# Causal attention with the value and output weights multiplied per head, head shares summed on VectorE; two helper steps of the expert blocks' end moved from GpSimd to VectorE

**Profile.** The page is one execution under the profiler, slowest core; times in us unless marked ns, Lnnn a source line. Parts: engine busy times, 40 slices in busy tenths (PEclk is TensorE's granted clock), DMA queues, the critical chain, the costliest instruction groups (busy, mean ns, idle before and its releaser), DMA issues.

```text
span 3960.6 us, 67966 instructions
## 1 busy us (share of the span) xinstructions
PE 3276.8 (83%) x24402; PEld 1895.5 (48%) x24402; DVE 2859.1 (72%) x8303; ACT 1944.0 (49%) x3667; POOL 850.0 (21%) x685
## 2 busy tenths in 40 slices
PE   4676766388898898987999999999579798898986
PEld 3665656122225243255776767777322225234255
DVE  4978888688885867624786867777689884876822
ACT  2322332068784765842333333333158674774842
POOL 2222222110110201001554545445210110200001
PEclk7777777699999999998999999999689999999998
DMA  3010110200010000000000000000200000010000
GB/s 62 1 33 0 33 33 1 62 17 20 1 32 6 15 23 1 2 1 33 1 1 1 1 1 1 1 1 1 62 17 15 7 30 8 5 32 1 2 1 22
DMA packets 65618, 58.12 MB, mean 15 GB/s; under 512 B 15040, under 2 KB 49152, under 8 KB 65280
## 3 DMA queue, kind: packets, MB, share of 16 engines
q1 hardware_dynamic: 65280, 53.78, 5.1%
HBM read 41.03 MB, written 12.19 MB: 13 GB/s over the span
## 4 chain that ended last, share of the span: by engine, by line
PE 57%; DVE 25%; ACT 6%; issue 5%; SPq 2%; DMA 2%; PEld 1%; POOL 1%; PEldq 0%; DVEq 0%; another core or an unknown queue 0%; ACTq 0%; POOLq 0%
DVE mpart L1182 10%; PE ps L1249 8%; PE ps L1610 6%; PE ps L1366 6%; PE ps L1377 5%; PE ps L1638 5%; PE ps L1237 5%; PE ps L1167 5%; DVE work L652 4%; DVE best L649 3%; PE ps L1624 3%; PE ps L1521 3%; ACT probs L1351 2%; PE ps L561 2%; PE ps L1525 1%
## 5 line engine op out<-in xcount | busy, mean ns | idle before, releaser
L1182 DVE TENSOR_REDUCE mpart<-ps 128x1 f32<-128x512 f32 x2048 | 1256.5, 679 | 193.1 <-PE ps L1167 180.0
L1351 ACT ACTIVATE probs<-ps 128x512 f32<-128x512 f32 x2048 | 1112.6, 597 | 442.5 <-PE ps L1237 397.7
L1249 PE MATMUL ps<-probs,v_aug 128*32 128x256 f32 x8192 | 667.8, 399 | 21.0 <-ACT attT L1343 11.6
L1167 PE MATMUL ps<-k_op,q_op 62*128 62x512 bf16 x2048 | 424.3, 411 | 169.6 <-DVE mpart L1182 131.9
L1237 PE MATMUL ps<-q_op,k_op 64*128 64x512 bf16 x2048 | 410.8, 398 | 86.7 <-SPq L150 40.8
L1666 ACT ACTIVATE c_p<-ps,c_shift 128x128 f32<-128x128 f32 (+7 forms) x256 | 190.3, 743 | 528.9 <-DVE c_shift L1710 528.9
L1415 DVE SCALAR_TENSOR_TENSOR src<-ps,wt,src 128x128 f32<-128x128 f32 x512 | 144.1, 344 | 418.7 <-PE ps L1377 418.7
L1237 PEld LDWEIGHTS ps<-q_op,k_op 64*128 64x128 bf16 x2048 | 99.0, 93 | 531.7 <-ACT probs L1351 401.8
L1756 POOL TENSOR_TENSOR c_p<-c_p,c_rec 128x128 f32<-128x128 f32 (+7 forms) x256 | 293.2, 1147 | 265.7 <-DVE c_rec L1717 265.0
L1249 PEld LDWEIGHTS ps<-probs,v_aug 128*32 128x32 f32 x8192 | 164.6, 109 | 313.8 <-issue 226.7
L1638 PEld LDWEIGHTS ps<-c_pT,c_v 128*128 128x128 f32 x2304 | 286.4, 192 | 56.9 <-issue 49.0
(11 more groups left out here) (233 smaller groups left out, 4692.5 us busy)
## 6 DMA issues: line engine op xcount, KB each, us to landing
q_op<-q_dram SPq DMA_DIRECT2D x384, 32.0 KB
v_win<-v_dram SPq DMA_DIRECT2D x32, 320.0 KB, 7.2
q_dram<-q_part SPq DMA_DIRECT2D x24, 256.0 KB, 2.1
k_op<-k_dram SPq DMA_DIRECT2D x64, 48.0 KB
v_dram<-v_tok SPq DMA_DIRECT2D x4, 512.0 KB, 3.6
f_w<-in_L_ffn_w SPq DMA_DIRECT2D x2, 1024.0 KB
k_op<-k_dram SPq DMA_DIRECT2D x64, 32.0 KB
q_op<-sh SPq DMA_DIRECT2D x128, 4.0 KB, 1.8
```

The source lines that it names most:

```text
L1167: pe.matmul(PS[:, MAX_AT + (i + r) % MAX_BANKS, :], q_op[rows, 2 * u + p, qt * P:(qt + 1) * P], k_op[rows, u, half * HALF:(half + 1) * HAL ...
L1182: dve.tensor_reduce(mpart[:, col:col + 1], PS[:, MAX_AT + (i + r) % MAX_BANKS, :], AX, ALU.max).then_inc(F["mxd"], 1)
L1249: ins = pe.matmul(PS[32 * h:32 * h + 32, 6, cols], v_aug[:, kt, u, :], probs[:, g % 2, h, cols], start=(kt == 0 and part == 0), stop=(kt = ...
L1351: act.activation(probs[:, g % 2, h, :], PS[:, i % SCORE_BANKS, :], ACT.Exp, scale=scale).then_inc(F["p"], 1)
```

**Old kernel.**

| | before |
|---|---|
| median of 3 runs | 3955.47 us (3943.3 to 3963.16) |
| profiled execution, span | 3962.56 us, 3960.6 us |
| TensorE matmul busy | 3276.8 us (83%) |
| TensorE weight load busy | 1895.5 us (48%) |
| VectorE busy | 2859.1 us (72%) |
| ScalarE busy | 1944.0 us (49%) |
| GpSimd busy | 850.0 us (21%) |
| chain that ended last, by engine | PE 57%, VectorE 25%, ScalarE 6%, issue 5% |

**Computes.**

```python
def _L0_attn_b_ref(x, w_aq, w_ak, w_av, w_ao):      # 8 heads of width 128, M = 128
    q = jnp.einsum('btm,mhd->bthd', x, w_aq)
    k = jnp.einsum('btm,mhd->bthd', x, w_ak)
    v = jnp.einsum('btm,mhd->bthd', x, w_av)
    q = _rope(q)
    k = _rope(k)
    s = jnp.einsum('bihd,bjhd->bhij', q, k) / D_HEAD
    ...
    p = jax.nn.softmax(s, axis=-1)
    o = jnp.einsum('bhij,bjhd->bihd', p, v)
    r = jnp.einsum('bihd,hdm->bim', o, w_ao)
    return r
...
    src = x + _gqa(x, qw, qb, kw, kb, vw, vb, ow, ob)   # expert block, 2 of 8 experts a token
    src = _rmsnorm(src, norm1_w)
    src = src + _moe(src, gate_w, w1, w2)
    return _rmsnorm(src, norm2_w)
```

**Modification.** Once, ahead of the causal stage's batches, TensorE transposes each head's value weights and multiplies them by its output weights (`c_wvo`), with ScalarE copying both results from PSUM. The value projection then uses `c_wvo`, so that what a head's weighing leaves in PSUM is already its share of the result, transposed. The 16 output multiplications of a batch, ScalarE's 16 copies to `c_oT` and VectorE's 16 additions to x are gone. VectorE instead adds each half of a head's result from PSUM to `c_rT` (16 operations a batch, the first two of them copies), at the start of the step that follows the weighing of tiles 3 and 7. At a batch's end TensorE transposes `c_rT` back (8 tiles) and VectorE adds it to x (2 operations). In the last batch's end of each expert block, the scaling by the root mean square and by the norm's weights, four GpSimd operations over 128x512, becomes eight VectorE operations over 128x128 that do both at once; the two GpSimd operations that break ties in the choice of experts become VectorE's.

```diff
-        def scaled_pool(pool):
+        def first_root_pool(pool):
             pool.wait_ge(F["ss"], NT)
             pool.tensor_scalar(rs[:, :], ss[:, :], 1.0 / P, RMS_EPS, ALU.mult, ALU.add).then_inc(F["sd"], 1)
             root_pool(pool, rs[:, :], F["sd"], 1).then_inc(F["rs"], 1)
+
+        def scaled_pool(pool):
             pool.wait_ge(F["rs"], 1)
...
-        def tied_pool(pool):
+        def tied(eng):
             tf, bf = ties[:, :, :].rearrange("p a b -> p (a b)"), beats[:, :, :].rearrange("p a b -> p (a b)")
-            pool.wait_ge(F["sel"], 2)
-            pool.tensor_tensor(tf, tf, lower[:, :], ALU.mult).then_inc(F["sel"], 1)
-            pool.wait_ge(F["sel"], 3)
-            pool.tensor_tensor(bf, bf, tf, ALU.add).then_inc(F["sel"], 1)
+            eng.wait_ge(F["sel"], 2)
+            eng.tensor_tensor(tf, tf, lower[:, :], ALU.mult).then_inc(F["sel"], 1)
+            eng.wait_ge(F["sel"], 3)
+            eng.tensor_tensor(bf, bf, tf, ALU.add).then_inc(F["sel"], 1)
...
+            elif kind == "scaled" and spare:
+                dve.wait_ge(F["rs"], 1)
+                for j in tiles:
+                    dve.scalar_tensor_tensor(src[:, j, :], src[:, j, :], rs[:, j:j + 1], f_n1[:, :], ALU.mult,
+                                             ALU.mult).then_inc(F["nrm"], 1)
+            elif kind == "tied" and spare:
+                tied(dve)
...
-        c_oT = csb("c_oT", [P, C_HEADS, T])
+        c_wvT = csb("c_wvT", [P, C_HEADS, P])
+        c_wvo = csb("c_wvo", [P, C_HEADS, P])
+        c_rT = csb("c_rT", [P, T])
...
-                    plan.append(("output", h - 1, i - 6) if h else None)
-            left = [C_HEADS - 3] if more else []
-            return plan, [("output", h, c) for h in left + [C_HEADS - 1] for c in range(2)]
-
-        def outputs_before(pieces_):
-            return sum(1 for piece in pieces_ if piece and piece[0] == "output")
...
+        def merged_tensor(pe):
+
+            for c in range(2):
+                pe.wait_ge(ln_zT, c + 1)
+                for h in range(4 * c, 4 * c + 4):
+                    ins = pe.transpose(PS[:, c, (h % 4) * P:(h % 4 + 1) * P], c_wv[:, h, :], ident[:, :])
+                ins.then_inc(C["wt"], 1)
+            for c in range(2):
+                pe.wait_ge(C["wtc"], c + 1)
+                for h in range(4 * c, 4 * c + 4):
+                    ins = pe.matmul(PS[:, c, (h % 4) * P:(h % 4 + 1) * P], c_wvT[:, h, :], c_wo[:, h, :], start=True,
+                                    stop=True)
+                ins.then_inc(C["vo"], 1)
+
+        def merged_scalar(act):
+            for c in range(2):
+                act.wait_ge(C["wt"], c + 1)
+                act.copy(c_wvT[:, 4 * c:4 * c + 4, :].rearrange("p a b -> p (a b)"), PS[:, c, :]).then_inc(C["wtc"], 1)
+            for c in range(2):
+                act.wait_ge(C["vo"], c + 1)
+                act.copy(c_wvo[:, 4 * c:4 * c + 4, :].rearrange("p a b -> p (a b)"), PS[:, c, :]).then_inc(C["voc"], 1)
...
-                    ins = pe.matmul(PS[:, bank, j * P:(j + 1) * P], zT[:, t0:t0 + P], c_wv[:, h, :], start=True, stop=True)
+                    ins = pe.matmul(PS[:, bank, j * P:(j + 1) * P], zT[:, t0:t0 + P], c_wvo[:, h, :], start=True, stop=True)
...
-            else:
-                pe.wait_ge(C["p"], NU)
+            piece_read(pe, before)
             if kind == "project":
                 if k + 1 == C_HEADS and c == 0:
                     pe.wait_ge(ln_zT, 2)
                 project_tensor(pe, (k + 1) % C_HEADS, c)
-            elif kind == "turn":
+            else:
                 for j in range(4 * c, 4 * c + 4):
                     pe.wait_ge(ln_z, j + 1)
                     ins = pe.transpose(PS[:, 7, (j % 4) * P:(j % 4 + 1) * P], z[:, j, :], ident[:, :])
                 ins.then_inc(ln_t, 1)
-            else:
-                pe.wait_ge(C["oc"], 2 * k + c + 1)
-                for j in range(4):
-                    t0 = (4 * c + j) * P
-                    ins = pe.matmul(PS[:, bank, j * P:(j + 1) * P], c_oT[:, k, t0:t0 + P], c_wo[:, k, :], start=True,
-                                    stop=True)
-                ins.then_inc(C["r"], 1)
-
+
+        def output_tensor(pe, c):
+            pe.wait_ge(C["acc"], 2 * C_HEADS - 1 + c)
+            pe.wait_ge(C["p"], NU)
+            for j in range(4):
+                t0 = (4 * c + j) * P
+                ins = pe.transpose(PS[:, 2 * c, j * P:(j + 1) * P], c_rT[:, t0:t0 + P], ident[:, :])
+            ins.then_inc(C["r"], 1)
...
-        def output_vector(dve, b, piece, before, bank=7):
-            kind, k, c = piece
-            dve.wait_ge(C["r"], outputs_before(before) + 1)
+        def output_vector(dve, b, c):
+            dve.wait_ge(C["r"], c + 1)
             xs = x[:, bass.ds(b * T + c * HALF, HALF)]
-            dve.tensor_tensor(xs, PS[:, bank, :], xs, ALU.add).then_inc(C["res"], 1)
+            dve.tensor_tensor(xs, PS[:, 2 * c, :], xs, ALU.add).then_inc(C["res"], 1)
...
-                    pe.wait_ge(C["oc"], 2 * h + i // 4)
+                    pe.wait_ge(C["acc"], 2 * h + i // 4)
...
-                if n == NU + TURN:
-                    for i, piece in enumerate(left[:-2]):
-                        piece_of_tensor(pe, piece, plan, i)
-            for i, piece in enumerate(left[-2:]):
-                piece_of_tensor(pe, piece, plan + left[:-2], 2 + i)
+            for c in range(2):
+                output_tensor(pe, c)
...
-            def outputs(n):
-                h, i = divmod(n, NT)
-                if i % 4 == 3:
-                    act.wait_ge(C["o"], n + 1)
-                    act.copy(c_oT[:, h, (i - 3) * P:(i + 1) * P], PS[:, 6, :]).then_inc(C["oc"], 1)
-
-            plan, left = beside(more)
-            for n in range(NU + WEIGH + 1):
-                if n > WEIGH:
-                    outputs(n - WEIGH - 1)
+            plan = beside(more)
+            for n in range(NU + TURN):
...
+            def gathered(n):
+                h, i = divmod(n, NT)
+                if i % 4 == 3:
+                    half = slice((i - 3) * P, (i + 1) * P)
+                    dve.wait_ge(C["o"], n + 1)
+                    if h:
+                        dve.wait_ge(C["acc"], 2 * h + i // 4 - 1)
+                        dve.tensor_tensor(c_rT[:, half], PS[:, 6, :], c_rT[:, half], ALU.add).then_inc(C["acc"], 1)
+                    else:
+                        dve.tensor_copy(c_rT[:, half], PS[:, 6, :]).then_inc(C["acc"], 1)
+
+            plan = beside(more)
+            for n in range(NU + WEIGH + 1):
+                if n > WEIGH:
+                    gathered(n - WEIGH - 1)
                 if n < NU:
                     maxima(n)
                 if 1 <= n < NU + 1:
                     reciprocals(n - 1)
-                if n >= TURN:
+                if TURN <= n < NU + TURN:
                     first_copies(n - TURN)
                 kind, k, c = (plan[n] if n < NU else None) or (None, 0, 0)
                 if kind == "project" and c < 4:
                     rotate_vector(dve, k, c)
-                elif kind == "output":
-                    output_vector(dve, b, plan[n], plan[:n])
 
                 if more and n in (ROOT_STEP - 2, ROOT_STEP - 1):
                     norm_moments(dve, b + 1, n - (ROOT_STEP - 2))
                 if more and n in (ROOT_STEP + 2, ROOT_STEP + 3):
                     norm_scaled(dve, b + 1, n - (ROOT_STEP + 2))
-            for i, piece in enumerate(left):
-
-                dve.wait_ge(C["res"], outputs_before(plan + left[:max(i - 1, 0)]))
-                output_vector(dve, b, piece, plan + left[:i], i if more else 2 + i)
...
+            for c in range(2):
+                output_vector(dve, b, c)
...
+                        first_root_pool(pool)
                         scaled_pool(pool)
...
-                scaled_pool(pool)
-                tied_pool(pool)
+                first_root_pool(pool)
...
+                merged_scalar(act)
...
-                for c in range(6):
+                for c in range(4):
                     if c == 2:
                         pe.wait_ge(loaded, 16 * (len(c_loads) - C_FIRST_LOADS))
+                    project_tensor(pe, 0, c, 2 + c)
+                merged_tensor(pe)
+                pe.wait_ge(C["voc"], 2)
+                for c in range(4, 6):
                     project_tensor(pe, 0, c, 2 + c)
```

More of the change, by code:

```diff
@@ L1473, in program @@
         C = {n: signal("c_" + n) for n in """
-            qk rc rs rot v vc s m0 m p rec pn pt ptv pts o oc r res
+            qk rc rs rot v vc s m0 m p rec pn pt ptv pts o acc r res wt wtc vo voc
         """.split()}
@@ L1493, in beside @@
                 else:
-                    plan.append(("output", h - 1, i - 6) if h else None)
-            left = [C_HEADS - 3] if more else []
-            return plan, [("output", h, c) for h in left + [C_HEADS - 1] for c in range(2)]
-        def outputs_before(pieces_):
```

(26 more changed lines are left out.)

**Outcome.** New time over old: 0.9898, so faster.

The changed kernel took 3914.84 us (median of 4 runs, 3910.31 to 3917.59), beside 3953.59 us (median of 4 runs, one more than before the prediction, 3943.3 to 3963.16) for the kernel before: a ratio of 0.9898, 95% interval 0.9879 to 0.9917, 38.8 us less.

A forecast was written before the change was run, and what follows sets the result against it. The prediction took TensorE to bound the causal stage. It summed -57 (output pieces) + 3.6 (transposes) + 2 (weights' product) + 12 (accumulation's place) - 7.2 (expert ends) to -47 us, rounded: 3908 us, between 3892 and 3928.

The forecast's parts named there:

- TensorE's queue bounds the stage, 57 us gross: Causal stage: TensorE is the bound, so removing 64 output pieces of 0.89 us from its queue saves 57 us.
- The accumulation's place gives back 12 us: Head's first step: VectorE accumulates 0.7 us before the maxima, making them some 0.4 us late; 32 heads give back 12 us.
- The other rival that the prediction named: Head's first four steps: VectorE sets the pace, late maxima stall exponentials, all 57 us used up, 3960 us; no separate chance.
- The new work, 3.6 us for transposes at batch ends and 2 us for the product of the weights: Causal stage: 8 transposes at each batch's end cost 0.9 us, 3.6 in all; the weights' product, once, costs 2 us.
- The expert ends, 7.2 us: Closing ends of both expert blocks: scaling and ties moved from GpSimd to VectorE save 3.6 us a block, 7.2 together.

**Why the prediction was right in its time and wrong about what gives time back.**

The forecast was 3908 us, in a range from 3892 to 3928; the kernel took 3914.84 us, 38.8 us less than before where 47 had been forecast. The main cause of the outcome is that TensorE bounds the causal stage and lost 64 output pieces of 0.89 us there. Steps 6 and 7 of a head, which held them, shrank from 3.79 and 2.62 us to 2.89 and 1.73, and the causal stage from 945.9 to 916.3 us. So about half of the 57 us was gained. The other half was lost mostly to TensorE's waits for VectorE, whose work the removed pieces had covered.

**TensorE's queue bounds the stage, 57 us gross.** Right. In the traces 46 of the 64 pieces lay in steps, whose two intervals are together 41.1 us shorter; the other 18 lay at the ends of batches, 16.0 us at 0.89 each.

**The accumulation's place gives back 12 us.** This step failed, in its cause and in its size. It said that VectorE, accumulating a head's share ahead of the first step's maxima, makes TensorE late by 0.4 us, in 32 heads (which is 12.8 us, not 12). The first steps did get longer, by 17.9 us in all, nearly all of it in heads 2 to 6 of each batch, 0.90 us in each. But with the accumulation cut from 512 columns to one they stayed as long (3.98 us a step, a head 26.59 us with and without the cut). With the output products alone cut down in the kernel before, and nothing accumulated at that step, the first step grew as well, from 3.31 to 3.81 us. What TensorE waits for is VectorE's copy of transposed probabilities, made in the last step of the head behind a maximum over 1024 columns of 1.22 us. The output product had covered that time: before the change TensorE waited 0.5 us in all for such copies in the causal stage, after it 16.3 us, in 28 places: 12.8 us at first steps of heads and 3.5 at the ends of the four batches. The first step of head 1, ahead of which no output product had stood, took 3.67 us before and after. With that maximum taken over 128 columns (0.29 us), the accumulations left as they are, the first step fell from 3.97 to 3.14 us, the causal stage to 888.4 us and the kernel to 3882.52 us. That shows the length of VectorE's work in the last step as the cause. The range held partly by luck: without this term the sum would have given 3897 us, 18 below what was measured, and it was only by chance that a wait put down to the wrong operation had the right sign and more than half of the size.

**What the rest of the chain looks like.** Giving TensorE the first projection ahead of the waiting transposes took on average 0.56 us off the first step of a head and put 0.59 on the second, where the second projection waited for the first rotation; the kernel took 3920.7 us. VectorE works in program order: maximum, copy, next copy, rotation; whoever moves one wait on TensorE meets the next one of the same chain. With the accumulation cut down as well, nothing more was gained (a head 26.32 us with either, the kernel 3919.57 us). The other rival that the prediction named, VectorE setting the pace of a head's first four steps so that all is used up, has the right engine and the wrong place and price: the second to fourth steps did not change by more than 0.01 us.

The Trainium skill, page Perfetto Trace Analysis, section Optimization Strategy, advises finding the gaps on the engine one optimizes for and following the semaphore to the instruction that ends them. The traces agree that this finds the cause: the gap of 0.59 us leads to the copy. But its length came from the maximum ahead of the copy on the same engine, and closing one gap by order moved it on.

**The new work, 3.6 us for transposes at batch ends and 2 us for the product of the weights.** The start of the stage up to the first scores is only 0.4 us longer, as most of the product ran beside the first head's rotation. The four batch ends, including the 3.6 us of transposes, are 8.0 us shorter where 16.0 - 3.6 = 12.4 had been implied. The trace shows the same kind of wait there (TensorE idle 0.87 us ahead of a transposition, for the copy, 3.5 us in four batches). With the last step's maximum over 128 columns, which reaches a batch's last head too, this wait was gone and the four ends took 61.3 us instead of 64.5: 3.2 of the 4.4 us have the same cause as the longer first steps. TensorE also waits 0.35 us at each end for VectorE's last accumulation, 1.4 us in all; no run took that away, so that its price is only read from the trace.

**The expert ends, 7.2 us.** Right, a little small. In the two traces the parts are 4.4 and 4.6 us shorter, and with this part of the change alone the kernel took 3948.45 us beside 3956.61, 8.2 us less (ratio 0.9978, 0.9969 to 0.9988). Eight VectorE operations of scaling took 2.19 us, and each operation on the ties 0.69 where GpSimd's took 1.26.

The Trainium skill, page GPSIMD Engine Reference, section Engine selection, says to put elementwise work on VectorE and puts GpSimd at about twice the time for two inputs. By this case's 1.26 us against 0.69 us, at 512 columns of fp32, the ratio is 1.8: the trace agrees.

The account of the causal stage: -41.1 us for the pieces in steps, -16.0 for those at batch ends, +17.9 in first steps, +1.3 in the steps between, +8.0 for what came at the batch ends, +0.4 at the start, -29.5 us in sum where -29.6 was measured. With the expert ends' 9.0 that is 38.5 us; the medians differ by 38.8.

**What to carry to other kernels.**

Side work on the bounding engine also covers the latency of others: before pricing its removal in full, lay the remaining work of that engine, between the handing over of an operand and its next use, against the in-order work of the engine that answers. Here, in the changed kernel, TensorE had work for 1.9 us from the end of a head's last scores to the transposes that waited, and VectorE needed 2.3 us from there to the end of its copy. Both could be read from the trace of the kernel before: TensorE's stretch was 2.6 us there, 0.9 of it the output product, which leaves 1.7, and VectorE's was the same 2.3 us. And an operation moved to a new place is not to be blamed for a new wait until cutting it down has moved the wait.

**What the runs showed of the hardware, and was not expected.**

An instruction that nearly vanishes does not free its time. An fp32 matmul of one column, two instructions with their weight loads, still made a step 0.22 us longer than no matmul at all; four fp32 matmuls of 128 columns, eight instructions, had taken 0.89 us, which is 0.22 each. Of what was taken off TensorE in this run, the three matmuls that were left out gained time, and the cut of the fourth from 128 columns to one gained none.
